# Graph stack on one core: six middle graphs written out, values cut by four tiles, layer 1 placed in the masks' memory

## The edit

The loop of three turns is gone: the six middle graphs are written out in each engine's program and every wait compares with a constant. The step lists of TensorE, VectorE and ScalarE are reordered (the first two are shown). The transposes of the adjacency rotate over the three banks of `late.gen` in place of a bank of their own (`tps`), and layer 1's third sum has a bank of its own. The first value part is made, cut and awaited by four tiles of eight at a time (`val 0 0 0`, `val 0 0 1`). Layer 1's weight tiles (three in place of four), values, sums and output lie in the masks' memory, so that the next graph's layer-0 values can be written while layer 1 is at work; the masks' row loads wait for the end of the previous graph's layer 1 (`post`). Layer 1 gets small buffers of its own (`mlhs1`, `meanb1`, `fac1`, ...), and some buffers of the end move into `late.Un`. The semaphore counts follow.

```diff
-A mask 0, A mask 1, A mask 2, L tp 2, A mask 3, L proj 2, L bc 2, L rows 2, L mean 2, A mask 4, L wt 2 0,
-L wt 2 1, L wt 2 2, L wt 2 3, A mask 5, A mask 6, A mask 7, A head 0 0, A head 0 1, A head 1 0,
-A head 1 1, A head 2 0, L tp 3, A head 2 1, L proj 3, A head 3 0, L bc 3, A head 3 1, A head 4 0,
-A head 4 1, L wt 3 0, L wt 3 1, L wt 3 2, L wt 3 3, A head 5 0, A head 5 1, A head 6 0, A head 6 1,
-L tp 4, L gproj, A head 7 0, A head 7 1, L gagg 0, L gagg 1, A tp 1 0, L gagg 2, L gagg 3, L gagg 4,
-L gagg 5, L gagg 6, L gagg 7, A tp 1 1, A proj 1, L gstat, A bc 1, L gq, A rows 1, L gout, A mean 1,
-C tr 0, A wt 1 0, C tr 1, A wt 1 1, C tr 2, A wt 1 2, C tr 3, A wt 1 3, C tr 4, C tp 0, C proj 0,
-C rows 0, C tr 5, C tr 6, C tr 7, C mean 0
+A mask 0, A mask 1, A mask 2, L tp 2, L proj 2, L bc 2, L rows 2, L mean 2, A mask 3, L wt 2 0, L wt 2 1,
+L wt 2 2, L wt 2 3, A mask 4, A mask 5, A mask 6, A mask 7, A head 0 0, A head 0 1, L tp 3, A head 1 0,
+L proj 3, L bc 3, A head 1 1, L wt 3 0, L wt 3 1, L wt 3 2, L wt 3 3, A head 2 0, A head 2 1, A head 3 0,
+A head 3 1, L tp 4, A head 4 0, L gproj, A head 4 1, A head 5 0, L gagg 0, L gagg 1, L gagg 2, L gagg 3,
+A head 5 1, L gagg 4, L gagg 5, L gagg 6, A head 6 0, A head 6 1, L gagg 7, A head 7 0, A head 7 1,
+L gstat, A tp 1 0, L gq, L gout, A tp 1 1, C tr 0, A proj 1, A bc 1, C tr 1, A rows 1, C tr 2, A mean 1,
+C tr 3, A wt 1 0, A wt 1 1, A wt 1 2, C tp 0, A wt 1 3, C tr 4, C proj 0, C rows 0, C tr 5, C tr 6,
+C mean 0, C tr 7
...
-A cut2 0, A val 0 1, L ln 2 0, L ln 2 1, L lin 2, A sel 0, L rows 2, A cut1 1, L rng 2, L arg 2, L val 2,
-L wt 2 0, L wt 2 1, L wt 2 2, A cut2 1, L wt 2 3, A sel 1, L post2 2 0, L post2 2 1, L post3 2 0,
-L post3 2 1, L ln 3 0, L ln 3 1, L lin 3, A sel 2, A sel 3, A sel 4, L rng 3, L arg 3, L val 3, L wt 3 0,
-A sel 5, L wt 3 1, L wt 3 2, L wt 3 3, A sel 6, L post2 3 0, L post2 3 1, L post3 3 0, L post3 3 1,
-L ln 4 0, L ln 4 1, A comb1 0, L lin 4, A sel 7, A comb2 0, L gcut1 0, A comb3 0, L gcut2 0, A comb1 1,
-A comb2 1, A comb3 1, L greg, C ln 0 0, C ln 0 1, A rows 1, C lin 0, A rng 1, A arg 1, L gcut1 1,
-A val 1, L gcut2 1, A wt 1 0, A wt 1 1, A wt 1 2, A wt 1 3, L gend, A post2 1 0, A post2 1 1, C rows 0,
-C rng 0, A post3 1 0, C arg 0, A post3 1 1, C val 0 0, C cut1 0, C degrees
+A val 0 0 1, A cut1 0 1, A cut2 0 1, L ln 2 0, L ln 2 1, L lin 2, A sel 0, L rows 2, L rng 2, L arg 2,
+L val 2, L wt 2 0, L wt 2 1, A val 0 1, L wt 2 2, L wt 2 3, A cut1 1, A cut2 1, L post2 2 0, L post2 2 1,
+L post3 2 0, L post3 2 1, L ln 3 0, L ln 3 1, L lin 3, A sel 1, A sel 2, L rng 3, L arg 3, L val 3,
+L wt 3 0, L wt 3 1, L wt 3 2, L wt 3 3, A sel 3, L post2 3 0, L post2 3 1, L post3 3 0, L post3 3 1,
+L ln 4 0, L ln 4 1, L lin 4, A sel 4, A sel 5, L gcut1 0, L gcut2 0, A comb1 0, A sel 6, A sel 7,
+A comb2 0, L greg, L gcut1 1, A comb3 0, L gcut2 1, A comb1 1, A comb2 1, A comb3 1, A rows 1, C ln 0 0,
+A rng 1, C ln 0 1, A arg 1, A val 1, A wt 1 0, A wt 1 1, L gend, C lin 0, A wt 1 2, A wt 1 3, C rows 0,
+A post2 1 0, A post2 1 1, C rng 0, A post3 1 0, C arg 0, A post3 1 1, C val 0 0 0, C cut1 0 0, C degrees,
+C cut2 0 0
...
-        tps = pb("tps", [P, N], BF16)
+
+        third = pb("early_third", [P, 512], F32)
...
-        early.M = sb("early_m", [P, 2, NT, N], FP8)
+        masks = sb("early_m", [P, 2 * NT * N + 64], FP8)
+        early.M = masks[:, 0:2 * NT * N].rearrange("p (g t n) -> p g t n", g=2, t=NT)
...
-        early.ring = early.M[:, :, :, :].rearrange("p g t n -> p (g t n)").bitcast(F32).rearrange("p (r n) -> p r n", n=N)
-        early.V1 = early.vf[:, VS:VS + L1W].rearrange("p (t c) -> p t c", t=NT)
-        early.U1 = early.vf[:, VS + L1W:VS + 2 * L1W].rearrange("p (t c) -> p t c", t=NT)
-        early.O1 = early.vf[:, VS + 2 * L1W:VS + 2 * L1W + N].rearrange("p (t c) -> p t c", t=NT)
-        early.ex1 = early.vf[:, VS + 2 * L1W + N:VS + 2 * L1W + 2 * N].rearrange("p (t c) -> p t c", t=NT)
-
-        late.ring = late.rings[:, :, :]
+        words = masks[:, :].bitcast(F32)
+        early.tiles = [words[:, n:n + N] for n in (0, N, 2 * N + NT)]
+        early.V1 = words[:, 3 * N + NT:3 * N + NT + L1W].rearrange("p (t c) -> p t c", t=NT)
+        early.U1 = words[:, 0:L1W].rearrange("p (t c) -> p t c", t=NT)
+        early.O1 = early.U1[:, :, 0:F]
+        early.ex1 = words[:, L1W:L1W + N].rearrange("p (t c) -> p t c", t=NT)
+
+        late.tiles = [late.rings[:, n, :] for n in range(RING)]
...
+        tbanks = [late.gen[:, b, :].bitcast(BF16) for b in range(3)]
...
+        def tile_of(layer, j):
+            tiles = of(layer).tiles
+            return tiles[(FIRST[layer] + j) % len(tiles)]
...
-            with eng.Fori(0, TURNS) as pair:
-                if "turn" in steps_of:
-                    steps_of["turn"](pair)
-                for n in range(2):
-                    go(order(name, "LAC"), Graph(pair, n))
-            if "turn" in steps_of:
-                steps_of["turn"](TURNS)
+            for n in range(B - 2):
+                go(order(name, "LAC"), Graph(0, n))
...
-                    wait(early, g, "f2_range", 1)
+                    if g.off >= 1:
+                        wait(early, g.next(-1), "post", 1)
...
-                nc.scalar.activation(AT[:, g.par, u, :], tps[:, :], ACT.Copy,
+                nc.scalar.activation(AT[:, g.par, u, :], tbanks[(u + 1) % 3], ACT.Copy,
...
-                if turn_at[0] is None:
-                    dve.wait_ge(dve_chain, steps[0])
-                else:
-                    dve.wait_ge(dve_chain, turn_at[0] * CHAIN_TURN + (CHAIN_FIRST + steps[0]))
+                dve.wait_ge(dve_chain, steps[0])
...
+                    s, ts = 1 - k, half_of(f)
+                    n = ts.stop - ts.start
+                    fac = st.fac[:, 2 + s, :].rearrange("p (t h o) -> p t h o", h=H, o=1)[:, ts, :, :]
+                    go(nc.vector.tensor_copy(Vf0[:, ts, :, s * E + D], fac[:, :, :, 0]))
+                    go(nc.vector.tensor_tensor(Vf0[:, ts, :, s * E:s * E + D],
+                                               Hn0[:, ts, 0:HD].rearrange("p t (h d) -> p t h d", h=H),
+                                               fac.to_broadcast([P, n, H, D]), ALU.mult))
...
+            def cut1(g, k, f=None):
+
+                c, ts = part_of(k), half_of(f)
+                link(nc.vector.tensor_tensor(R0[:, ts, :, c], Vf0[:, ts, :, c], hi0[:, ts, :, c], ALU.subtract))
+
+            def cut2(g, k, f=None):
+
+                c, ts = part_of(k), half_of(f)
+                nc.vector.tensor_tensor(low0[:, ts, :, c], R0[:, ts, :, c], mid0[:, ts, :, c], ALU.subtract)\
                     .then_inc(early.S["v_ready"], 1)
...
-                    if j >= RING:
-                        wait(st, g, "tile_done", DONE[layer] + j - RING + 1)
-                    nc.vector.scalar_tensor_tensor(st.ring[:, n % RING, :], fb_of(layer), st.fac[:, 1, j:j + 1],
+                    ring = len(st.tiles)
+                    if j >= ring:
+                        wait(st, g, "tile_done", DONE[layer] + j - ring + 1)
+                    nc.vector.scalar_tensor_tensor(tile_of(layer, j), fb_of(layer), st.fac1[:, 1, j:j + 1],
                                                    AT[:, g.par, j, :].bitcast(U8), ALU.max, ALU.min)\
                         .then_inc(st.S["weights"], 1)
...
-                elif f:
-                    wait(st, g, "gen_free", USE[1]["agg"] + 1)
                 else:
-                    wait(st, g, "act_slot", L1_SLOT + 2)
+                    wait(st, g, "act_slot", L1_SLOT + 2 + f)
...
+                if layer == 1 and f:
+                    dve.sem_inc(early.S["post"], 1)
...
-                if u:
-                    wait(prep, g, "at_ready", u)
-                elif g.off >= 1:
-                    wait(prep, g.next(-1), "at_ready", NT)
+                if u >= 3:
+                    wait(prep, g, "at_ready", u - 2)
+                else:
+                    if u == 0 and g.off >= 1:
+                        wait(prep, g.next(-1), "at_ready", NT)
+                    if g.off >= 2:
+                        wait(late, g.next(-2), "gen_free", USE[4]["q"] + 1 + u)
                 for t in range(NT):
-                    last = nc.tensor.transpose(tps[:, t * P:(t + 1) * P], A16[:, t, u * P:(u + 1) * P], identb[:, :])
+                    last = nc.tensor.transpose(tbanks[(u + 1) % 3][:, t * P:(t + 1) * P], A16[:, t, u * P:(u + 1) * P], identb[:, :])
...
+                    if g.off >= 1:
+                        wait(early, g.next(-1), "act_slot", EARLY["act_slot"])
                     wait(prep, g, "at_ready", NT)
                 else:
                     wait(early, g, "act_slot", max(i - 1, 1))
                 alone()
                 for j in range(NT):
+                    if i == 0 and j == HT:
+                        wait(early, g, "v_ready", 2)
+                        alone()
...
```

(126 more changed lines are left out.)

12 lines of the change are left out of this document (removed).

## The computation

```python
h = relu(layernorm(x));  x = x + L0(h, adj)   # 8 heads of 32, masked softmax, elu; then one head of 128, elu, + h
h = relu(layernorm(x));  x = x + L1(h, adj)   # one head, masked softmax, elu
h = relu(layernorm(x));  x = x + L2(h, adj)   # one head, masked softmax
h = relu(layernorm(x));  x = x + L3(h, adj)   # region = w h K1, batch norm; people = w^T region K2, batch norm

# L0, heads:
e = leaky_relu(f1[..., :, None] + f2[..., None, :], 0.2)
att = softmax(where(adj > 0, e, -9e15), axis=-1)
hp = elu(einsum('bhij,bhjd->bhid', att, h))
```

## The kernel as it stood

| | |
|---|---|
| median of 3 runs | 1800.76 us (1800.27 to 1805.32) |
| the profiled execution, its own time | 1806.49 us |
| its span in the profile | 1804.2 us |
| mean granted TensorE clock | 0.925 |
| TensorE (PE) busy | 1525.3 us, 85% |
| VectorE (DVE) busy | 1328.7 us, 74% |
| ScalarE (ACT) busy | 907.7 us, 50% |
| share of PE, DVE and issue in the chain that ended last | 64%, 20%, 7% |

### One profiled run, no edit

How to read it: one execution, slowest core, us unless ns; L and a number is a source line. 1 busy time by engine, 2 the same in 40 slices (tenths; PEclk the granted TensorE clock), 3 DMA queues, 4 the chain that set the end, 5 groups by cost and what they waited for, 6 DMA issues and landing times.

```text
span 1804.2 us, 51612 instructions
## 1 busy us (share of the span) xinstructions
PE 1525.3 (85%) x21588; PEld 1306.5 (72%) x21588; DVE 1328.7 (74%) x2532; ACT 907.7 (50%) x1804; POOL 18.2 (1%) x43
## 2 busy tenths in 40 slices
PE   1696799897999699897999699897989799865587
PEld 0486589875987589875997589876987599855553
DVE  2558788958897688948897689958896789845424
ACT  4443745556454645556454645555554634512214
POOL 0000000000000000000000000000000000000000
PEclk9797999998999899998999899998999899987788
DMA  4221111201220111202220111102210001004003
GB/s 132 71 85 48 47 60 50 61 13 71 73 72 2 61 60 50 61 13 71 73 72 2 61 60 50 61 13 71 85 60 13 25 25 50 2 34 130 1 4 93
DMA packets 55118, 94.19 MB, mean 52 GB/s; under 512 B 5664, under 2 KB 35616, under 8 KB 54880
## 3 DMA queue, kind: packets, MB, share of 16 engines
q1 hardware_dynamic: 54880, 90.80, 15.7%
HBM read 79.37 MB, written 11.27 MB: 50 GB/s over the span
## 4 chain that ended last, share of the span: by engine, by line
PE 64%; DVE 20%; issue 7%; ACT 4%; DMA 1%; DVEq 0%; POOL 0%; SPq 0%; ACTq 0%; POOLq 0%
PE early_mps L1213 14%; PE late_gen L1248 13%; PE early_mps L1196 12%; PE early_mps L1248 5%; PE late_gen L1306 4%; PE early_gen L1161 3%; PE early_gen L1225 2%; PE late_gen L1284 2%; PE late_gen L1161 2%; DVE early_m L918 2%; PE late_gen L1225 2%; DVE early_hn L946 1%; PE early_gen L1248 1%; DVE xres L1011 1%; DVE early_vf L907 1%
## 5 line engine op out<-in xcount | busy, mean ns | idle before, releaser
L1213 PE MATMUL early_mps<-early_vf,early_m 128*128 128x66 bf16 x12288 | 401.3, 194 | 26.9 <-ACT early_vf L630 19.8
L1213 PEld LDWEIGHTS early_mps<-early_vf,early_m 128*128 128x128 fp8e4 x12288 | 397.3, 97 | 34.4 <-issue 33.4
L1196 PE MATMUL early_mps<-early_vf,ADJ 128*128 128x264 bf16 x1536 | 215.0, 302 | 50.5 <-DVE early_vf L907 45.9
L1248 PE MATMUL late_gen<-late_hn,late_ring 128*128 128x129 f32 x2048 | 233.6, 276 | 4.9 <-DVE late_ring L937 4.9
L918 DVE TENSOR_SCALAR early_m<-early_fb,early_nf 128x1024 fp8e4<-128x1024 f32 x320 | 217.7, 748 | 27.2 <-issue 13.2
L1248 PEld LDWEIGHTS late_gen<-late_hn,late_ring 128*128 128x128 f32 x2048 | 231.6, 193 | 6.0 <-issue 5.8
L1196 PEld LDWEIGHTS early_mps<-early_vf,ADJ 128*128 128x128 fp8e4 x1536 | 155.7, 102 | 108.8 <-issue 59.1
L616 ACT ACTIVATE early_m<-early_fb,early_bigf 128x1024 uint8<-128x1024 f32 x192 | 206.2, 1140 | 24.4 <-PE early_mps L1213 15.1
L925 DVE TENSOR_TENSOR early_m<-early_m,ADJ 128x1024 uint32<-128x1024 uint32 x128 | 151.1, 1221 | 15.2 <-ACT early_m L616 9.3
L937 DVE SCALAR_TENSOR_TENSOR late_ring<-late_ht,late_fac,ADJ 128x1024 f32<-128x1024 f32 x128 | 156.7, 1279 | 2.8 <-PE late_gen L1248 2.2
L937 DVE SCALAR_TENSOR_TENSOR early_m<-early_fb,early_fac,ADJ 128x1024 f32<-128x1024 f32 x64 | 79.9, 1282 | 91.8 <-PE early_gen L1248 77.6
(11 more groups left out here) (236 smaller groups left out, 2094.9 us busy)
## 6 DMA issues: line engine op xcount, KB each, us to landing
adj_in<-in_adj SPq DMA_DIRECT2D x64, 512.0 KB, 4.8
early_fb<-rows_dram SPq DMA_DIRECT2D x64, 512.0 KB, 4.2
xres<-in_x SPq DMA_DIRECT2D x8, 512.0 KB, 4.2
gt_dram<-late_hn SPq DMA_DIRECT2D x7, 512.0 KB, 2.7
early_vf<-gt_dram SPq DMA_DIRECT2D x14, 256.0 KB, 5.4
x_dram<-xres SPq DMA_DIRECT2D x6, 512.0 KB, 5.6
ADJ<-x_dram SPq DMA_DIRECT2D x6, 512.0 KB, 7.9
out<-ADJ SPq DMA_DIRECT2D x12, 256.0 KB, 2.9
```

Of the source, the lines that this page charges most:

```text
L1196: last = nc.tensor.matmul(early.mps[:, i % 2, 0:H * E], AT[:, g.par, j, i * P:(i + 1) * P], V0[q][:, j, :, E:2 * E], start=(j == 0 and q = ...
L1213: last = nc.tensor.matmul(early.mps[:, k % 2, i * 2 * E:(i + 1) * 2 * E], early.M[:, h % 2, j, (HT * f + i) * P:(HT * f + i + 1) * P], V0[ ...
L1248: last = nc.tensor.matmul(banks[b][:, c:c + E1], tile[:, i * P:(i + 1) * P], st.V1[:, j, :], start=(j == 0 and i == tiles[0]), stop=(j == ...
```

## A guess before measuring

The prediction took the kernel to be bound by TensorE, busy 180.9 us of a 201.6 us middle graph. Its terms made about 9 us a graph, about 63 us over seven turns, giving 1738 us, range 1700 to 1778.

## Timing with the edit

Change in run time: -2.7%.

The kernel after takes 1753.88 us (median of 4 runs, 1749.14 to 1758.3) against 1802.68 us before: 48.8 us less, a ratio of 0.9729 (95% interval 0.9689 to 0.9768). The forecast was 1738 us in 1700 to 1778.

What follows compares the result with a forecast made beforehand.

Steps and rivals of the forecast that it cites:

- The loop: VectorE's path before the mask sum: the loop's turn costs 2.84 us of issue every second graph, 1.4 us a graph.
- The values in halves: Wait before the first mask sum: only the first halves of three value passes are needed, about 3.5 us less.
- The transposes of the new graph ahead of the last tiles: Turn between graphs: moving them takes out a drain of about 1 us and a transpose of about 1 us.
- The clock: First mask sum: with the wait gone it starts nearer to full clock, some 2 us.
- The transpose banks: Waits for the one bank, 48.1 us, lie mostly in the shadow of VectorE's path; three banks bring 1 us a graph.
- Start and tail: Before the first and after the last turn between graphs: both keep their time.
- The way to the other side: New order and layer-1 data in masks' memory: fresh waits, 10 us a graph or more, about 1808 us; slower 0.05.

## Looking back

### Why the prediction was right, and where its sum was not

**Main cause.** The kernel gained 48.8 us (1802.68 to 1753.88 us) because TensorE gets sooner from a graph's layer-1 sum to the next graph's first mask sum. That stretch fell from 28.0 to 22.4 us in the mean of its seven turns, 39 us in all, and a middle graph from 201.2 to 193.9 us. The gain needs the new order of steps and the three transpose banks together. With only the transposes put back on one bank in the new kernel the time was 1797.3 us, nearly that of before; with the loop written out and the three banks in the old order it was 1788.4 us.

**How good the number was.** My terms came to about 9 us a graph, 63 us in all. The stretch that I counted them on gave 5.6 us a turn. The rest of the 48.8 us came from places that I gave nothing. That the time still lay well inside the range is in part luck.

**The loop.** I took 2.84 us of issue every second graph, 1.4 us a graph. The size came out, the account did not: with the loop written out alone the time fell by 9.5 us, 1.5 us a middle graph, but three turns have only two passages between them, and VectorE's issue waits there were 5.8 us in all. What gave the other 3.7 us is open.

**The values in halves.** I credited about 3.5 us a graph, less a little for the second wait. The mechanism was right, the size was not: with the values whole again the new kernel took 1763.6 us, 9.7 us more, 1.4 us a middle graph. The mask sum starts 3.3 us earlier, but waits 1.0 us for the second halves, and it works 5.3 us instead of 4.7 us, as most of it runs at the lower clock.

**The transposes of the new graph ahead of the last tiles.** I credited 2 us a graph, for a drain and a transpose less on VectorE's path. With them put back a middle graph took 2.3 us more, and the kernel 1763.9 us, 10.0 us more. But only 1.0 us of the 2.3 is idle time; 1.3 us are products that ran longer. So the total was near, and the path gave about half of it.

**The clock.** I credited 2 us a graph for a mask sum nearer to full clock. This is the step that failed. It presupposed that the wait would be gone, and the wait for the values grew from 45.9 to 60.0 us. TensorE idles 5.8 us ahead of the mask sum, and its first products run at a granted clock of 0.50 (2.80 us for twelve). The first mask sum took 5.0 us before and takes 5.3 us after, in the mean of seven. "TensorE: Matmul & The Clock Gate" of the Trainium skill, section "Why this matters for your kernels", asks for no long idle gaps between bursts of matmuls. The trace agrees, with 0.50 behind 5.8 us of idling. That page also tells, under "A second HAM failure mode: psum-queue depth-cycling", of short idle stretches between groups of matmuls that make the clock fall and rise. With the new kernel's transposes on one bank the trace agrees in three of seven graphs: behind waits of 1.43 and 0.88 us the clock fell to 0.50 to 0.56, and twelve products took 2.7 to 2.9 instead of 1.58 us; in the other four it stayed at 1.00, and they took 1.56 us.

**The transpose banks.** I credited three banks only 1 us a graph, since most of the 48 us of waits lay in the shadow of VectorE's path. Taken alone that is about what they bring: 3.2 us in the old order, hardly clear of noise, where the wait for the values took over (36.9 to 83.8 us). What I missed is that the new order draws the transposes together ahead of the layer-1 tiles. There one bank costs 43 us: 2.7 us a middle graph of idling, and 3.7 us of products that run longer. So the small credit for the banks and the gain of the order cannot be priced apart.

**Start and tail.** I gave them nothing. The first mask sum begins 5.5 us earlier (70.0 against 75.5 us), and from the last mask sum to the end the profiles differ by 3.5 us.

**The way to the other side.** I feared fresh waits from three weight tiles and from layer 1 in the masks' memory. There are none of size: with layer 1 back in its old place and four tiles the kernel took 1754.6 us, the same. The later row loads were not undone in any run. ScalarE waits 23.5 us for them instead of 3.6 us, but TensorE's own wait for VectorE's masks rose only from 2.1 to 6.9 us.

**What the order alone brought.** The banks in the old order left 1788.4 us, the whole change 1753.9 us. Of these 34.5 us the halves and the moved transposes make 9.7 + 10.0 us, if such parts add up. Some 15 us are left for the rest of the order. The traces offer ScalarE's mask steps for it, which no longer stand two in a row ahead of a head sum's drain: that wait fell from 19.8 to 2.5 us. Against it stand 13.6 us of longer waits for VectorE's masks and weight tiles. No run tested this by itself.

### What to carry to other kernels

A wait in the shadow of another wait can be worth next to nothing until the steps are reordered, and most of the gain then (3.2 us and 43 us here): try a resource and the order that it permits together, and price neither by undoing the other. When TensorE waits for another engine, the time to read is that from its last work to its next, since a removed wait ahead of the real one only lengthens the real one. Credit a faster clock only where the idle stretch itself goes away: here it went from 8.2 to 5.8 us, and the products behind it stayed at 0.50.

### What the runs showed of the hardware that was not expected

The granted clock also fell while TensorE was recorded busy all the time. In the new order the sums of one and of three columns follow each other, and the last products of layer 4 come right behind them (stretch, us, PE, PEld, DVE, ACT, POOL, PEclk, DMA; the kernel after):

```profile
925.50:929.00 3.50, 3.50 (x34) 3.50 (x34) 3.46 (x4) 0.70 (x2) 0.00 (x0) 1.00 0.00 0
929.00:931.68 2.68, 2.68 (x74) 2.64 (x74) 2.65 (x3) 1.44 (x5) 0.00 (x0) 0.68 0.02 6
931.68:935.00 3.32, 3.32 (x10) 1.15 (x8) 3.18 (x8) 0.00 (x0) 0.00 (x0) 0.50 0.00 0
```

The 48 products of 512 columns that follow take 13.08 us. In the kernel before, where products of 512 columns stand between the two kinds of narrow ones, they take 10.52 us, though those wide ones were slower themselves (40.6 us in all, 28.8 us after):

```profile
931.54 13.08 PE L1332 MATMUL late_gen<-ADJ,late_ring 128*128 128x512 fp8e4 x48
```

```profile
979.22 10.52 PE L1306 MATMUL late_gen<-ADJ,late_ring 128*128 128x512 fp8e4 x48
```

Over the whole span the loss thus moved more than it grew: 103.2 instead of 86.9 us for the 48 products of each graph, 28.8 instead of 40.6 us for the wide ones. No run changed this order alone, so that it comes from the order of these products is argued, not shown.
